# Sort positions for two buckets per scan, and degree one-hots for four columns per comparison

## The diff under test

Buckets are taken in pairs. One scan adds two masks at once: the even bucket's mask holds 4, the odd one's 4096, so that the running sum carries both ranks, in different bits; an edge picks its half by the bit of its bucket. The last column of the scan gives the totals, and the counting pass is gone. The bucket's offset is no longer the start of the scan: ScalarE scales the identity by the offset, in two parts (`spread_out`), and TensorE multiplies it with the masks, which are all kept (`add_offset`), while VectorE ranks the src key; the dst positions are made after 14 of the 25 src rounds. In the placing, the two one-hots of dst are made for four columns by one comparison each, and all buffers are eight deep. `codes`, `local`, `hot` and others now lie in the room of the masks.

```diff
+BOTH = (TILES + 1) // 2
+MIDDLE = 14
+LOW_BITS, ONE, SECOND = 11, 4, 4096
...
-    U = 4
+    U = 8
...
+        masks = sb("masks", [EP, 2 * BOTH, EC], F16)
...
-        dst_lo, dst_hi = sb("dst_lo", [EP, EC], F32), sb("dst_hi", [EP, EC], F32)
+        dst_lo, dst_hi = sb("dst_lo", [EP, EC + QUAD], F16), sb("dst_hi", [EP, EC + QUAD], F16)
...
-            def count(b, q):
-                dve.wait_ge(counted[t], b + 1)
-                dve.tensor_scalar(mask[:, q, :], hi16[:, :], c.iota[0:EP, bass.ds(b, 1)], 0.0, ALU.is_equal, ALU.add,
-                                  accum_out=tot[:, bass.ds(b, 1)]).then_inc(counted[t], 1)
...
+        def dve_rank(dve, t, first, last):
+
+            def marks(q):
+                if t == "src":
+                    dve.wait_ge(shifted["dst"], 4 * q + 12)
+                for b, one in ((2 * q, ONE), (2 * q + 1, SECOND)):
+                    dve.tensor_scalar(masks[:, bass.ds(b, 1), :].rearrange("p a c -> p (a c)"), hi16[t][:, :],
+                                      c.iota[0:EP, bass.ds(b, 1)], float(one), ALU.is_equal, ALU.mult
+                                      ).then_inc(masked[t], 1)
+
+            def both(q, k, more):
+                dve.wait_ge(masked[t], 2 * q + 2)
+                dve.wait_ge(tailed[t], q + 1)
+                dve.wait_ge(picked[t], q + 1)
+                dve.tensor_tensor_scan(cum[:, k, :], masks[:, bass.ds(2 * q, 1), :].rearrange("p a c -> p (a c)"),
+                                       masks[:, bass.ds(2 * q + 1, 1), :].rearrange("p a c -> p (a c)"), 0.0,
+                                       ALU.add, ALU.add).then_inc(scanned[t], 1)
+                if more:
+                    marks(q + 1)
+                dve.wait_ge(scanned[t], q + 1)
+                dve.tensor_copy(tail[:, bass.ds(q, 1)], cum[:, k, EC - 1:EC]).then_inc(tailed[t], 1)
+                dve.wait_ge(usedhit[t], q + 1)
+                dve.scalar_tensor_tensor(out=hit[:, k, :], in0=both16[t][:, :], scalar=c.iota[0:EP, bass.ds(q, 1)],
+                                         in1=cum[:, k, :], op0=ALU.is_equal, op1=ALU.mult).then_inc(picked[t], 1)
...
-            def bucket(b, q):
-                dve.wait_ge(masked[t], b + 1)
-                dve.tensor_tensor_scan(cum[:, q, :], mask[:, q, :], c.zeros[0:EP, :], off[0:EP, bass.ds(b, 1)],
-                                       ALU.add, ALU.add).then_inc(scanned[t], 1)
-                dve.wait_ge(picked[t], b + 1)
-                mark(b + 1, 1 - q)
-                dve.wait_ge(scanned[t], b + 1)
-                dve.wait_ge(usedhit[t], b + 1)
-                dve.tensor_tensor(hit[:, q, :], mask[:, q, :], cum[:, q, :], ALU.mult).then_inc(picked[t], 1)
...
-            dve_positions(dve, "dst", c.buc_d)
-            dve_positions(dve, "src", c.buc_s)
+            dve_keys(dve, "dst")
+            dve_rank(dve, "dst", 0, BOTH - 1)
+            dve_offsets(dve, "dst", c.buc_d)
+            dve_keys(dve, "src")
+            dve_rank(dve, "src", 0, MIDDLE)
+            dve_positions(dve, "dst")
+            dve_rank(dve, "src", MIDDLE, BOTH - 1)
+            dve_offsets(dve, "src", c.buc_s)
+            dve_positions(dve, "src")
...
-                dve.tensor_scalar(hot[:, k, :], c.iota16[0:EP, :], ptile[:, bass.ds(t, 1)], None, ALU.is_equal)
-                dve.tensor_scalar(dlo[:, k, :], c.iota16[0:EP, 0:P], dst_lo[:, bass.ds(t, 1)], None, ALU.is_equal)
-                dve.tensor_scalar(dhi[:, k, :], c.iota16[0:EP, 0:TILES], dst_hi[:, bass.ds(t, 1)], None,
-                                  ALU.is_equal).then_inc(onehot, 1)
+                if k % QUAD == 0:
+                    dve.wait_ge(spread, t + QUAD)
+                    many = min(QUAD, EC - t) if isinstance(t, int) else QUAD
+                    for to, of, wide in ((dlo, dst_lo, P), (dhi, dst_hi, TILES)):
+                        dve.tensor_tensor(to[:, k:k + many, :],
+                                          c.iota16[0:EP, 0:wide].unsqueeze(1).broadcast_to([EP, many, wide]),
+                                          of[:, bass.ds(t, many)].unsqueeze(2).broadcast_to([EP, many, wide]),
+                                          ALU.is_equal).then_inc(degreed, 1)
+                dve.tensor_scalar(hot[:, k, :], c.iota16[0:EP, :], ptile[:, bass.ds(t, 1)], None, ALU.is_equal
+                                  ).then_inc(onehot, 1)
...
+            def spread_out(t, b, k):
+                act.wait_ge(shifted[t], 2 * b + 2)
+                for w in range(2):
+                    nc.scalar.activation(diag[:, k, w, :], c.ident[0:EP, 0:EP], ACT.Copy,
+                                         scale=off_parts[:, bass.ds(b, 1), w]).then_inc(diagonal[t], 1)
...
+        def add_offset(pe, t, b, k):
+            for w in range(2):
+                pe.wait_ge(diagonal[t], 2 * b + w + 1)
                 for a in range(2):
...
+                    last = pe.matmul(accs[1][0:EP, a, 0:HC], diag[:, k, w, :],
+                                     masks[:, bass.ds(b, 1), a * HC:(a + 1) * HC].rearrange("p a c -> p (a c)"),
                                      start=False, stop=False)
-                last.then_inc(usedhit[t], 1)
...
+                last.then_inc(shifted[t], 1)
...
+            with pe.Fori(0, TILES // 8) as i:
+                for q in range(2):
+                    for k in range(4):
+                        add_offset(pe, "dst", 8 * i + 4 * q + k, k)
+                    add_rank(pe, "src", 2 * i + q, q)
...
             def place(t, k, turn):
+                if k % QUAD == 0:
+                    pe.wait_ge(degreed, (2 * U // QUAD) * turn + 2 * (k // QUAD) + 2)
                 pe.wait_ge(onehot, t + 1)
                 pe.wait_ge(paid, t + 1)
```

More of the change, by code:

```diff
@@ L182, in sort_edges @@
         sem(s) for s in "local_ready turned evicted local_stored".split())
-    filled = sem("filled")
+    filled, degreed = sem("filled"), sem("degreed")
     sent = [sem(f"sent{s}") for s in range(4)]
     loaded = {"dst": sem("loaded_dst"), "src": sem("loaded_src")}
-    split, counted, summed, based, ended, table, masked, scanned, picked, usedhit, pos_whole = (
+    split, totalled, summed, based, ended, table, masked, scanned, picked, usedhit, pos_whole = (
         {t: sem(f"{s}_{t}") for t in ("dst", "src")}
-        for s in ("split counted summed based ended table masked scanned picked usedhit "
+        for s in ("split totalled summed based ended table masked scanned picked usedhit "
                   "pos_whole").split())
-    U = 4
+    tailed, offset, diagonal, shifted = (
+        {t: sem(f"{s}_{t}") for t in ("dst", "src")}
+        for s in "tailed offset diagonal shifted".split())
+    given = sem("given")
+    U = 8
     B = BATCH
@@ L199, in sort_edges @@
         pay1, pay2 = sb("pay1", [EP, EC], F32), sb("pay2", [EP, EC], F32)
-        hi16, mask = sb("hi16", [EP, EC], F16), sb("mask", [EP, 2, EC], F16)
+        hi16 = {t: sb(f"hi16_{t}", [EP, EC], F16) for t in ("src", "dst")}
+        both16 = {t: sb(f"both16_{t}", [EP, EC], F16) for t in ("src", "dst")}
+        shift = {t: sb(f"shift_{t}", [EP, EC], I32) for t in ("src", "dst")}
+        masks = sb("masks", [EP, 2 * BOTH, EC], F16)
+        tail, tail_i = sb("tail", [EP, BOTH], F32), sb("tail_i", [EP, BOTH, 2], I32)
+        off_i, off_parts = sb("off_i", [EP, 2, 2 * BOTH], I32), sb("off_parts", [EP, 2 * BOTH, 2], F32)
+        diag = sb("diag", [EP, 4, 2, EP], F16)
         cum, hit = sb("cum", [EP, 2, EC], F32), sb("hit", [EP, 2, EC], F32)
         plo, ptile = sb("plo", [EP, EC], F32), sb("ptile", [EP, EC], F32)
-        dst_lo, dst_hi = sb("dst_lo", [EP, EC], F32), sb("dst_hi", [EP, EC], F32)
-        tot = sb("tot", [EP, TILES], F32)
+        turn_lo, turn_at = sb("turn_lo", [EP, EC], F32), sb("turn_at", [EP, EC], F32)
+        dst_lo, dst_hi = sb("dst_lo", [EP, EC + QUAD], F16), sb("dst_hi", [EP, EC + QUAD], F16)
+        tot = sb("tot", [EP, BOTH, 2], F32)
         out_of, edge = sb("out_of", [EP, HC], F32), sb("edge", [EP, 1], F32)
         small_i = sb("small_i", [P, 2, TILES], I32)
-        nt, inc, off = (sb(n, [P, TILES], F32) for n in ("nt", "inc", "off"))
+        nt, inc = (sb(n, [P, TILES], F32) for n in ("nt", "inc"))
+        off = sb("off", [P, 2 * BOTH], F32)
         col_i, col_f, endc = sb("col_i", [TILES, 2], I32), sb("col_f", [TILES, 1], F32), sb("endc", [TILES, 1], F32)
@@ L211, in sort_edges @@
         l12 = sb("l12", [EP, U, 2, P], F16)
-        hot = sb("hot", [EP, U, ET], F16)
         dlo, dhi = sb("dlo", [EP, U, P], F16), sb("dhi", [EP, U, TILES], F16)
-        u1, u2, u3 = (sb(n, [P, ET], I32) for n in ("u1", "u2", "u3"))
         few = sb("few", [EP, 4, B, 3], I32)
-        field, local = sb("field", [P, ET], F32), sb("local", [P, LOCALS * P], F16)
-        codes = sb("codes", [P, ET, CODES], BF16)
+        room = masks[:, :, :].rearrange("p b c -> p (b c)")
+        codes = room[:, 0:ET * CODES].bitcast(BF16).rearrange("p (t f) -> p t f", f=CODES)
```

(188 more changed lines are left out.)

## The program it belongs to

```python
def reference(x, src, dst, ...):
    edge_index = jnp.stack([src, dst])
    x = x + gat(layernorm(x), edge_index)    # edges grouped by src
    x = x + experts0(layernorm(x))
    x = x + gcn2(layernorm(x), edge_index)   # edges grouped by dst
    x = x + experts1(layernorm(x))
    return x
# in gat:  out_h = segment_sum(att[:, :, None] * h[col], row, n)
# in gcn:  deg = segment_sum(ones, col, n); segment_sum(xl[row] * norm[:, None], col, n)
```

## The kernel as it stood

| | us |
|---|---|
| measured, median of 3 (lowest to highest) | 6682.32 (6675.53 to 6697.83) |
| the profiled execution, own time | 6686.1 |
| its span | 6684.3 |
| sort: dst keys loaded, VectorE starts on them | 39.2 |
| first scatter of GpSimd | 255.0 |
| first VectorE instruction of the unpacking | 1117.3 |
| first VectorE instruction of the next stage | 1162.2 |

### Its profile

One profiled execution on the slowest core, in us unless ns is written; L12 is line 12 of the kernel. 1 busy time (PEld: TensorE's weight loads), 2 busy tenths in 40 slices (PEclk: granted clock), 3 DMA queues, 4 the chain that ended last, 5 costly groups with the idle time before them and its releaser, 6 DMA issues. The chain is left out here.

```text
span 6684.3 us, 99078 instructions
## 1 busy us (share of the span) xinstructions
PE 4366.8 (65%) x18579; PEld 2908.9 (44%) x18579; DVE 3867.8 (58%) x9359; ACT 1992.6 (30%) x6721; POOL 3727.1 (56%) x3556
## 2 busy tenths in 40 slices
PE   2369996688878885795455555576655555427991
PEld 1125553466555664563233333345433333424660
DVE  7999998688888887234444444323444444530005
ACT  0018885377777773221000000031000000001221
POOL 0378887377777771474577777503777777021004
PEclk9799998788999986897677888787688887658995
DMA  2000001444444455212433333402333334232213
GB/s 103 0 1 1 1 1 32 121 121 119 120 120 121 118 116 128 70 50 93 128 102 101 103 102 103 76 10 73 103 102 102 103 102 97 90 116 92 77 57 121
DMA packets 451023, 567.88 MB, mean 85 GB/s; under 512 B 198909, under 2 KB 346493, under 8 KB 450709
## 3 DMA queue, kind: packets, MB, share of 16 engines
q0 software_dynamic: 154144, 359.82, 20.4%
q1 hardware_dynamic: 245769, 155.79, 8.1%
q10 hardware_dynamic: 51052, 51.61, 2.3%
HBM read 474.21 MB, written 99.17 MB: 86 GB/s over the span
## 5 line engine op out<-in xcount | busy, mean ns | idle before, releaser
L773 POOL DMA_INDIRECT conv_sent<-t_x,conv_few x1664 | 1627.3, 978 | 656.2 <-issue 459.1
L1530 PE MATMUL conv_sum<-conv_sent,conv_oh 128*128 128x256 f32 x3328 | 1202.5, 524 | 1092.8 <-DMA conv_sent<-t_x,conv_few 671.0
L1530 PEld LDWEIGHTS conv_sum<-conv_sent,conv_oh 128*128 128x128 f32 x3328 | 832.4, 262 | 1462.8 <-DVE acc_conv L1549 1015.4
L1549 DVE TENSOR_TENSOR acc_conv<-acc_conv,conv_sum 128x256 f32 x1664 | 701.4, 422 | 1188.8 <-PE conv_sum L1530 832.6
L861 POOL DMA_INDIRECT attend_rows<-t_h,attend_few x880 | 929.5, 1056 | 335.9 <-issue 272.6
L961 ACT ACTIVATE attend_wr<-attend_rows,attend_wr 128x64 f32<-128x64 f32 x3520 | 863.3, 334 | 3.6
L271 POOL DMA_INDIRECT slots_dst<-sort_few x544 | 703.2, 1293 | 181.5 <-issue 156.0
L787 ACT COPY conv_few<-idx_d 128x4 int32 (+1 forms) x416 | 80.6, 194 | 2079.4 <-DMA conv_sent<-t_x,conv_few 2079.4
L509 PE MATMUL sort_acc<-sort_hot,sort_l 128*128 128x440 f16 x3128 | 646.8, 348 | 0.0
L921 PE MATMUL attend_ps_sum<-attend_wr,attend_oh 128*128 128x260 f32 x1760 | 546.4, 439 | 104.2 <-DVE acc_heads L1067 104.2
L992 DVE TENSOR_REDUCE attend_pmax<-attend_ps_max 128x4 f32<-128x1024 f32 x440 | 536.5, 1220 | 5.3 <-PE attend_ps_max L898 3.3
(11 more groups left out here) (434 smaller groups left out, 6431.7 us busy)
## 6 DMA issues: line engine op xcount, KB each, us to landing
attend_line<-locals SPq DMA_DIRECT2D x110, 256.0 KB, 3.4
conv_sent<-t_x,conv_few POOLq DMA_INDIRECT x1664, 2.8
experts_w<-in_L_ffn_w_dram SPq DMA_DIRECT2D x16, 1024.0 KB, 10.1
attend_rows<-t_h,attend_few POOLq DMA_INDIRECT x880
slots_dst<-sort_few POOLq DMA_INDIRECT x544
slots_in<-zeros SPq DMA_DIRECT2D x1, 8192.0 KB
experts_x<-slots_in SPq DMA_DIRECT2D x8, 1024.0 KB, 5.9
slots_out<-experts_y POOLq DMA_DIRECT2D x8, 896.0 KB
```

The source lines that it names most:

```text
L773: pool.indirect_dma_start(out=ring[:, QUAD * h + k, :], out_offset=None, in_=table[:, :], in_offset=bass.IndirectOffsetOnAxis(ap=few[:, h, ...
L1530: pe.matmul(ps_sum[:, QUAD * (k % 2) + m, 0:D], oh[:, QUAD * k + m, :], sent[:, QUAD * k + m, :], start=True, stop=True).then_inc(scattere ...
L1549: dve.tensor_tensor(here, here, ps_sum[:, QUAD * (k % 2) + m, 0:D], ALU.add).then_inc(added, 1)
```

## Measured

The edit saved 1.2% of the run time.

| | before | after |
|---|---|---|
| measured, median, us | 6684.66 | 6602.53 (6599.63 to 6610.74) |
| ratio, 95% interval | | 0.9878 (0.9862 to 0.9895) |
| profiled span, us | 6684.3 | 6598.0 |
| first scatter starts | 255.0 | 217.6 |
| last scatter starts | 1150.9 | 1072.0 |

What follows compares the result with a forecast made beforehand. GpSimd's 544 scatters bound the sort: 430 to 455 out by 925 us, the rest at 1.3 us, ending near 1055 to 1090 us; some 75 us saved, later stages only shifting, gives 6608 us, range 6545 to 6660.

Steps and rivals of the forecast that it cites:

- the scatters hide most of VectorE's gain: End of the sort: GpSimd's scatters set it, so of about 190 us won on VectorE some 75 us arrive.
- The earlier dst positions: Before the placing: dst positions come out 35 us earlier, after 14 src rounds, with the first scatter near 218 us.
- The scatters' pace in the placing: From 218 to 925 us scatters take 1.55 to 1.65 us each, so some 430 to 455 go out.
- A column of the placing: In the placing: a column goes from 0.826 us to an estimated 0.77 us; four TensorE products alone are 0.73 us.
- the forecast 322 us: Start of the placing: near 322 us instead of 461 us.
- the forecast 925 us: End of the placing: near 925 us, at 0.77 us a column.
- 105 us saved on each key: VectorE's ranking of a key: 85 instead of 190 us, with 25 paired rounds and no counts.
- 50 us given back: Cost of the offsets: about 10 us beside the src ranks and about 40 us after the src totals.
- The rival for slower: In the placing: four-column comparisons hold up GpSimd, 2.1 us per scatter, last ends near 1210 us, kernel 6740 us; slower 0.05.
- What the early start is worth: Scatters ahead of and in the placing: sent from 218 us on at 1.55 to 1.65 us each.

## Looking back

### Why the prediction was right, and which of its steps missed

The forecast was 6608 us, 74 us faster; measured were 6602.53 us, 82 us faster. The main cause: the sort ended with GpSimd's 544 scatters, before and after, and the change moved their last start from 1150.9 to 1072.0 us, 78.9 of the 81.8 us by which the sort's end moved. By the clock, 37.4 us of these are the first scatter's earlier start (255.0 to 217.6 us) and 41.5 us the shorter time from first to last start (895.9 to 854.4 us). By cause the split is another: the earlier start alone is worth little (see the early start below); what counts is how soon VectorE's part is over and how many scatters go out beside it. VectorE's own work got shorter by much more, and most of that ended in a wait: it reaches the unpacking 186.5 us earlier and then waits 121.82 us at the sort's last barrier, where it waited 17.29 us.

- **That the scatters hide most of VectorE's gain** held. With 8 of 32 batches of scatters left in the sort, the changed kernel's next stage started at 953.1 us and that of the kernel before at 1154.8 us: 201.7 us, against 81.8 us with all scatters. In the kernel before, leaving them out moved that start by only 7.4 us, from 1162.2 us: its two chains were nearly of one length.
- **The earlier dst positions** were forecast for 218 us and came at 217.6 us. With the pairs of buckets alone, and the placing as before, the kernel took 6649.5 us; the scatters started 37.5 us earlier, kept their old pace in the placing (1.70 us each), and the sort ended 41.5 us earlier.
- **The scatters' pace in the placing** was forecast as 1.55 to 1.65 us and measured 1.58 us, and that is partly luck. The forecast expected no faster scatters: it took the old pace, 1.61 us per GpSimd instruction, as that of a scatter. But of those 124 instructions in 200 us only 118 were scatters, the others copies of indices; per scatter it was 1.69 us before. So a wrong unit stood where a real gain came, from 1.69 to 1.58 us. With 1.69 us the forecast's own sum would have sent some 24 fewer scatters out by 925 us and ended some 30 us later (an estimate: 707 us / 1.6 and / 1.69, the difference at 1.3 us each). With the new placing alone the pace was 1.58 us too; the kernel took 6654.18 us and its sort ended 32.1 us earlier, held there by the unpacking and its stores and not by the scatters, whose last start had moved by 53.1 us: VectorE waited 10.2 us at the barrier, as it did with most scatters left out.
- **A column of the placing** is the step that was wrong in kind. The forecast had VectorE win enough to leave TensorE as the bound, at an estimated 0.77 us. Measured were 0.79 us, with VectorE busy 200.00 of 200 us. Without scatters the column took 0.768 us and VectorE had idle time (198.28 of 200 us): it is the scatters that stretch VectorE's comparisons in the changed kernel, the widest from a mean of 442 to 490 ns. The miss, about 782 x 0.026 = 20 us over the placing, was made up by a start at 306 instead of the forecast 322 us, so the placing ended at 928 us, near the forecast 925 us. That too is luck: the forecast's own terms, 105 us saved on each key and 50 us given back, put the start at 301 us when taken from its 461 us, and at 307 us when taken from VectorE's first placing instruction of before (467.2 us); 322 us doesn't follow from them.
- **The rival for slower**, comparisons for four columns that hold up GpSimd more than the old ones, named a real thing: in the placing the slow scatters now take 1.78 and 1.47 us, where nearly all took 1.35 us. But about every second one goes through in 0.96 us, and the mean fell from 1353 ns (pairs with the old placing) to 1235 ns.
- **What the early start is worth** the forecast took at the old pace, and that was too much. Beside the paired src rounds only one scatter gets out per round of 3.35 us, 12 scatters between 217.5 and 254 us. With the dst positions made eight rounds later, the first scatter came 27.8 us later and the last only 7.2 us; the kernel took 6615.5 us, 13.0 us more (what is beyond the sort's end lies within the spread of the later stages).
- **Deeper buffers** have no part of their own: pairs with eight buffers and one-hots column by column took 6654.89 us, with four 6649.5 us, and their last scatters start at 1112.2 and 1112.0 us.

### What to carry to other kernels

Where two engines share a stage, look for what ends its last barrier before counting a saving: VectorE reached the last part of its work 186 us earlier here, and 82 us arrived, since GpSimd's scatters were the longer chain. A shorter chain beside the bound one pays by when it lets that one start and by how much it holds it up meanwhile; the pace of the bound engine has to be read stretch by stretch, as it differs with what its neighbour runs (3.35, 1.58 and 1.27 us per scatter in one kernel), and in the unit that the sum counts: per scatter, not per instruction of GpSimd. Moving the start of a stream into a stretch where it hardly gets through is worth far less than the time on the clock.

### What the runs showed of the hardware

The pace of a scatter follows which instructions VectorE runs beside it, and not only how busy VectorE is: it was busy 200.00 of 200 us in the placing before and after. In the placing before, nearly each scatter took 1.35 us, one per 1.65 us, which is two columns of 0.826 us; with comparisons for four columns slow and fast ones alternate. GpSimd in the placing, with pairs and the old placing, then in the changed kernel, and VectorE's comparisons for four columns there:

```profile
599.12 1.35 POOL L288 DMA_INDIRECT slots_dst<-sort_few  x1 [0.30 <-issue]
600.77 1.35 POOL L288 DMA_INDIRECT slots_dst<-sort_few  x1 [0.31 <-issue]
```

```profile
704.15 1.47 POOL L288 DMA_INDIRECT slots_dst<-sort_few  x1 [0.30 <-issue]
705.93 0.95 POOL L288 DMA_INDIRECT slots_dst<-sort_few  x1 [0.30 <-issue]
707.19 1.78 POOL L288 DMA_INDIRECT slots_dst<-sort_few  x1 [0.30 <-issue]
709.28 0.95 POOL L288 DMA_INDIRECT slots_dst<-sort_few  x1 [0.30 <-issue]
```

```profile
704.12 0.68 DVE L479 TENSOR_TENSOR sort_dlo<-iota,sort_dst_lo 128x512 f16<-128x512 f16 x1
...
707.19 0.68 DVE L479 TENSOR_TENSOR sort_dlo<-iota,sort_dst_lo 128x512 f16<-128x512 f16 x1
707.79 0.35 DVE L479 TENSOR_TENSOR sort_dhi<-iota,sort_dst_hi 128x196 f16<-128x196 f16 x1
```

The slow scatters are those that start together with such a comparison. Of the 127 scatters between 500 and 700 us, the 50 that start within 0.04 us of a 128x512 one took 1.47 to 1.99 us, and none of the other 77 took more than 1.40 us.

The longest ones stand beside the unpacking's comparisons, 3.83 and 7.49 us long (VectorE, then GpSimd, of the changed kernel):

```profile
944.48 3.83 DVE L509 TENSOR_TENSOR sort_masks<-sort_masks,iota 128x3520 bf16<-128x3520 f32 x1
...
949.65 7.49 DVE L509 TENSOR_TENSOR sort_masks<-sort_masks,iota 128x7040 bf16<-128x7040 f32 x1
```

```profile
945.58 3.56 POOL L288 DMA_INDIRECT slots_dst<-sort_few  x1 [0.30 <-issue]
...
950.75 7.23 POOL L288 DMA_INDIRECT slots_dst<-sort_few  x1 [0.30 <-issue]
```

In all these stretches a scatter that starts while VectorE runs an instruction with two SBUF inputs ends about 0.8 us after that instruction, or after the one directly behind it. Beside the unpacking's comparisons it ends at 949.14 and 957.98 us, against their ends at 948.31 and 957.14 us; beside the comparisons for four columns at 705.62 and 708.97 us, against 704.80 us (the first of the two) and 708.14 us (the second). Beside the new src rounds it ends at 226.17 us, against the scan's end at 225.40 us.

The Trainium skill, page "SBUF — State Buffer", section "Who interferes with whom", has VectorE and GpSimd share one port pair as an exclusive lock: a VectorE instruction in a two-port mode takes the pair, and one with two SBUF inputs takes its read side and so contends with a GpSimd instruction that reads SBUF. The trace agrees with the waiting of the scatters, whose offsets lie in SBUF (the tile `sort_few`): 7.23 us instead of 0.96 us. The same section infers that a comparison such as these (a `tensor_tensor`) doesn't stall the descriptors that GpSimd generates for a DMA; here the scatters beside them wait, and the measurement decides.

Two things stay open. The first is why only one scatter gets through per round of the new src ranks (3.35 us), against two per round of the old ones (2.95 us), which had a scan and a product with two SBUF inputs as well. A scatter that starts in the new product waits for the scan behind it too; one that starts in the old product doesn't, as these rows of the kernel before show (VectorE, then GpSimd): it ends at 408.41 us, while the scan runs to 409.32 us.

```profile
406.59 0.98 DVE L371 TENSOR_TENSOR sort_hit<-sort_mask,sort_cum 128x782 f32<-128x782 f16 x1
407.47 1.85 DVE L365 TENSOR_TENSOR_SCAN sort_cum<-sort_mask,sort_off,zeros 128x782 f32<-128x782 f16 x1
...
407.45 0.96 POOL L271 DMA_INDIRECT slots_dst<-sort_few  x1 [0.30 <-issue]
```

Which difference does it (the scan of two f16 masks, or the product of three operands) wasn't tried. The second is why a scatter beside the old placing's one-column comparisons alone took 1.35 us, and beside those that are left in the new one 0.96 us.
